# Routing of three mixture-of-experts layers: four rounds of reduce and mask replaced by an eight-maximum instruction, a threshold and a counted tie

## The edit

The four rounds are gone. For each of the 16 tiles of tokens one instruction writes the eight largest of `key` in falling order (`eight_best`); the sixteen carry no wait between them, only one behind the last. The fourth of the eight is a threshold: experts above it are chosen, and of those equal to it, counted in order of the experts by a scan that restarts at each token (`within`), as many as are still missing. For the slots, `pos + 1` is kept where `sel` is 1 and zero elsewhere, a second pass of sixteen such instructions sorts it, and the first four, less one, are the slots. So choice j of a token is now the one with the j-th highest slot, and no longer the j-th best score. The weights come from one comparison, one product and one sum over tiles of four times the full width. Layer 0 still uses `take_best` for its groups.

```diff
--- before.py
+++ after.py
@@ -230,7 +230,11 @@
         key = sp.sb("key", [P, NT, E])
         sel = sp.sb("sel", [P, NT, E])
         eq = sp.sb("eq", [P, NT, E])
-        hot = [sp.sb(f"hot{j}", [P, NT, E]) for j in range(K)]
+        hot = sp.sb("hot", [P, NT, K, E])
+        above = sp.sb("above", [P, NT, E])
+        within = sp.sb("within", [P, NT, E])
+        best = sp.sb("best", [P, NT, 8])
+        placed = sp.sb("placed", [P, NT, 8])
         tot = sp.sb("tot", [P, E, NT])
         keep = sp.sb("keep", [P, E, NT])
         upto = sp.sb("upto", [P, E, NT])
@@ -318,7 +322,33 @@
 
                     ch.link(nc.vector.tensor_scalar(sel[:, :, :], key[:, :, :], -2 * BIG, None, ALU.is_lt))
 
+                def eight_best(to, of):
+
+                    for t in range(NT):
+                        nc.vector.max(to[:, t, :], of[:, t, :]).then_inc(chain, 1)
+                    ch.count += NT
+                    dve.wait_ge(chain, ch.count)
+
+                def choose():
+
+                    eight_best(best, key)
+                    last = wide(best[:, :, K - 1:K], E)
+                    ch.link(nc.vector.tensor_tensor(above[:, :, :], key[:, :, :], last, ALU.is_gt))
+                    ch.link(nc.vector.tensor_tensor(eq[:, :, :], key[:, :, :], last, ALU.is_equal))
+                    ch.link(nc.vector.tensor_tensor_scan(over[:, :, :].rearrange("p t e -> p (t e)"),
+                                                         within[:, :, :].rearrange("p t e -> p (t e)"),
+                                                         eq[:, :, :].rearrange("p t e -> p (t e)"), 0.0, ALU.mult, ALU.add))
+                    ch.link(nc.vector.tensor_reduce(m1[:, :, 0], above[:, :, :], AX_X, ALU.add))
+                    ch.link(nc.vector.tensor_scalar(m1[:, :, 0], m1[:, :, 0], -1.0, float(K), ALU.mult, ALU.add))
+                    ch.link(nc.vector.tensor_tensor(over[:, :, :], over[:, :, :], wide(m1, E), ALU.is_le))
+                    ch.link(nc.vector.tensor_tensor(eq[:, :, :], eq[:, :, :], over[:, :, :], ALU.mult))
+                    ch.link(nc.vector.tensor_tensor(sel[:, :, :], above[:, :, :], eq[:, :, :], ALU.add))
+
                 dve.wait_ge(w_in, 16 * n_in)
+                nc.vector.memset(within[:, :, :], 1.0).then_inc(chain, 1)
+                ch.count += 1
+                dve.wait_ge(chain, ch.count)
+                ch.link(nc.vector.memset(within[:, :, 0:1], 0.0))
                 nc.vector.memset(keep[:, :, :], 1.0).then_inc(chain, 1)
                 ch.count += 1
                 dve.wait_ge(chain, ch.count)
@@ -343,7 +373,7 @@
                     kg = key[:, :, :].rearrange("p t (g e) -> p (t g) e", g=GR)
                     gg = gsel[:, :, :].rearrange("p t g -> p (t g)").unsqueeze(2).broadcast_to([P, NT * GR, E // GR])
                     ch.link(nc.vector.tensor_tensor(kg, kg, gg, ALU.add))
-                take_best(key, hot, sel, E)
+                choose()
                 dve.sem_inc(chosen, 1)
 
                 dve.wait_ge(ranked, 1)
@@ -379,9 +409,10 @@
                 ch.link(nc.vector.scalar_tensor_tensor(out=pos[:, :, :],
                                                        in0=begins_at.unsqueeze(1).broadcast_to([P, NT, E]), scalar=unit,
                                                        in1=pos[:, :, :], op0=ALU.mult, op1=ALU.add))
-                for j in range(K):
-                    ch.link(nc.vector.tensor_tensor(eq[:, :, :], hot[j][:, :, :], pos[:, :, :], ALU.mult))
-                    ch.link(nc.vector.tensor_reduce(where[:, :, j], eq[:, :, :], AX_X, ALU.add))
+                ch.link(nc.vector.scalar_tensor_tensor(out=key[:, :, :], in0=pos[:, :, :], scalar=1.0, in1=sel[:, :, :],
+                                                       op0=ALU.add, op1=ALU.mult))
+                eight_best(placed, key)
+                ch.link(nc.vector.tensor_scalar(where[:, :, :], placed[:, :, 0:K], -1.0, None, ALU.add))
                 ch.link(nc.vector.tensor_copy(slot_d[:, :, :], where[:, :, :]))
                 if cap:
                     ch.link(nc.vector.tensor_scalar(past[:, :, :], where[:, :, :], OOB, None, ALU.is_ge))
@@ -390,9 +421,13 @@
                 ch.link(nc.vector.tensor_copy(slot[:, :, :], where[:, :, :]))
 
                 dve.wait_ge(exped, 1)
-                for j in range(K):
-                    ch.link(nc.vector.tensor_tensor(eq[:, :, :], hot[j][:, :, :], ex[:, :, :], ALU.mult))
-                    ch.link(nc.vector.tensor_reduce(wt[:, :, j], eq[:, :, :], AX_X, ALU.add))
+                each = [P, NT, K, E]
+                ch.link(nc.vector.tensor_tensor(hot[:, :, :, :], key[:, :, :].unsqueeze(2).broadcast_to(each),
+                                                placed[:, :, 0:K].unsqueeze(3).broadcast_to(each), ALU.is_equal))
+                ch.link(nc.vector.tensor_tensor(hot[:, :, :, :], hot[:, :, :, :],
+                                                ex[:, :, :].unsqueeze(2).broadcast_to(each), ALU.mult))
+                ch.link(nc.vector.tensor_reduce(wt[:, :, :].rearrange("p t j -> p (t j)"),
+                                                hot[:, :, :, :].rearrange("p t j e -> p (t j) e"), AX_X, ALU.add))
                 if renorm:
                     ch.link(nc.vector.tensor_reduce(denom[:, :], wt[:, :, :], AX_X, ALU.add))
                 else:
```

## What the kernel has to compute

```python
logits = flat @ router_w.T
scores = jax.nn.softmax(logits, axis=-1)
_, topk_idx = jax.lax.top_k(logits + router_bias, K)          # K = 4, a tie goes to the lower expert
topk_w = jnp.take_along_axis(scores, topk_idx, axis=-1)
topk_w = topk_w / topk_w.sum(axis=-1, keepdims=True)
...
order = jnp.argsort(e_flat)                                   # tokens of one expert side by side
pos = jnp.arange(P) - starts[e_s]
slot = jnp.where(pos < CAP, pos, CAP)                         # layers 2 and 3: over the capacity, dropped
...
out = jnp.zeros_like(flat).at[tok_table.reshape(-1)].add((y * w_table[..., None]).reshape(-1, d))
```

## Baseline

| what | us |
|---|---|
| median of 3 runs (lowest, highest) | 2926.12 (2922.68, 2927.64) |
| the profiled execution, its own time | 2925.24 |
| its span in the profile | 2923.5 |
| TensorE busy, share of the span | 2296.0, 79% |
| VectorE busy, share of the span | 1591.0, 54% |
| ScalarE busy, share of the span | 1322.2, 45% |
| GpSimd busy, share of the span | 927.1, 32% |

### Profiler output for the unedited kernel

One profiled execution on the slowest core, in us unless ns is written; L12 is line 12 of the kernel. 1 busy time (PEld: TensorE's weight loads), 2 busy tenths in 40 slices (PEclk: granted clock), 3 DMA queues, 4 the chain that ended last, 5 costly groups with the idle time before them and its releaser, 6 DMA issues. The chain is left out here.

```text
span 2923.5 us, 40558 instructions
## 1 busy us (share of the span) xinstructions
PE 2296.0 (79%) x11552; PEld 1807.6 (62%) x11552; DVE 1591.0 (54%) x4140; ACT 1322.2 (45%) x4166; POOL 927.1 (32%) x1053
## 2 busy tenths in 40 slices
PE   3599989997469999999998973468991229999787
PEld 2477776665247777777787762456880217777666
DVE  3677762224346666776684235553334577766324
ACT  1355553331157666666674121464770105555321
POOL 0355550005233333333340000540007006555325
PEclk9999999997689999999999985788995559999788
DMA  5400012323300000000000100611543000000354
GB/s 211 164 25 25 25 38 89 93 89 116 123 0 1 1 1 1 1 1 1 1 1 28 48 25 2 252 54 45 161 147 103 16 15 23 5 1 1 122 164 140
DMA packets 95446, 172.41 MB, mean 59 GB/s; under 512 B 17875, under 2 KB 73135, under 8 KB 93625
## 3 DMA queue, kind: packets, MB, share of 16 engines
q1 hardware_dynamic: 76856, 126.47, 12.7%
q0 software_dynamic: 18432, 44.05, 4.8%
HBM read 111.76 MB, written 65.01 MB: 60 GB/s over the span
## 5 line engine op out<-in xcount | busy, mean ns | idle before, releaser
L1222 POOL TENSOR_TENSOR a_s<-a_s,a_rinv 128x128 f32<-128x128 f32 (+1 forms) x512 | 243.3, 505 | 263.5 <-DVE a_rinv L1398 259.5
L1349 ACT ACTIVATE a_s<-a_s,a_nmax 128x128 f32<-128x128 f32 (+1 forms) x512 | 227.7, 446 | 181.5 <-DVE a_nmax L1392 177.2
L851 POOL DMA_INDIRECT f_yg<-y,l_slot x128 | 126.3, 987 | 383.8 <-issue 366.6
L1789 POOL TENSOR_TENSOR a_rcos<-a_qk,a_cos 128x1280 f32<-128x1280 f32 x32 | 93.2, 2911 | 403.8 <-ACT a_qk L1963 403.8
L211 POOL DMA_INDIRECT xg<-all_xn,l_slot_d x192 | 194.0, 1011 | 39.3 <-issue 39.3
L605 DVE TENSOR_TENSOR e_hid<-e_gate,e_pG 128x128 f32<-128x128 f32 (+1 forms) x192 | 59.3, 309 | 234.5 <-ACT e_gate L580 234.5
L1288 PE MATMUL a_pv<-a_pT,a_v 128*128 128x256 f32 x512 | 161.1, 397 | 17.8 <-ACT a_pT L1359 17.8
L2063 DVE SCALAR_TENSOR_TENSOR a_s<-a_pS,all_cmask 128x384 f32<-128x384 f32 x128 | 71.4, 558 | 172.9 <-PE a_pS L1870 172.9
L1268 PE MATMUL a_ring<-a_kT,a_qT 128*128 128x256 f32 x512 | 163.4, 403 | 0.0
L1392 DVE TENSOR_REDUCE a_nmax<-a_s 128x1 f32<-128x128 f32 (+1 forms) x512 | 156.7, 348 | 8.8
L1388 DVE SCALAR_TENSOR_TENSOR a_s<-a_ring,all_cmask 128x384 f32<-128x384 f32 x256 | 139.9, 547 | 25.0 <-PE a_ring L1268 22.5
(11 more groups left out here) (289 smaller groups left out, 6481.5 us busy)
## 6 DMA issues: line engine op xcount, KB each, us to landing
e_xs<-xg SPq DMA_DIRECT2D x176, 128.0 KB, 2.2
y<-e_ys SPq DMA_DIRECT2D x176, 128.0 KB, 1.7
l_wres<-in_L_resident SPq DMA_DIRECT2D x3, 4224.0 KB
xg<-blank_zeros SPq DMA_DIRECT2D x4, 3072.0 KB
s_w<-in_L_bank SPq DMA_DIRECT2D x32, 384.0 KB, 4.0
l0e_wres<-in_L_resident SPq DMA_DIRECT2D x4, 2432.0 KB
f_w<-in_L_bank SPq DMA_DIRECT2D x16, 448.0 KB, 3.2
f_w<-in_L_shared SPq DMA_DIRECT2D x14, 448.0 KB, 3.7
```

The source lines that it names most:

```text
L851: nc.gpsimd.indirect_dma_start(out=yg[i % GR][:, :], out_offset=None, in_=y, in_offset=bass.IndirectOffsetOnAxis(ap=slot[:, t, j:j + 1], a ...
L1222: last = nc.gpsimd.tensor_tensor(rows, rows, rinv[:, h, t:t + 1].broadcast_to([P, hi - lo]), ALU.mult)
L1349: last = nc.scalar.activation(s[:, h % SLOTS, lo:hi], s[:, h % SLOTS, lo:hi], ACT.Exp, bias=nmax[:, h % SLOTS, t:t + 1], accum_out=rsum[:, ...
```

## Timing with the edit

Run time went down by 1.5%.

| | us (lowest to highest) | ratio to before, 95% interval |
|---|---|---|
| before, run beside it | 2924.4 (2915.54 to 2927.64) | |
| after | 2879.94 (2875.93 to 2884.22) | 0.9853 [0.9823, 0.9882] |
| before, on another occasion | 2921.38 (2915.64 to 2928.62) | |
| after, a second time, beside it | 2884.17 (2874.97 to 2889.53) | 0.987 [0.985, 0.9889] |

The kernel got 37 to 45 us faster. The profiled execution of after took 2883.78 us, 41.5 less than that of before.

What follows compares the result with a forecast made beforehand. VectorE alone was taken to set the three routing windows. Removing 99.0 us and adding 57.9 gave 41.1 us less, from 2925.2 to 2884.1; the range was 2877 to 2898.

Steps and rivals of the forecast that it cites:

- VectorE's chain alone sets the routings: Routings of layers 0, 2 and 3: VectorE alone sets their 161.87 us, and each microsecond saved moves all that follows.
- Removed widths, added elementwise work: Routings: 40 chained full-width instructions and one `sel` each go, 99.0 us; choice and slots add 17.1, scans 4.3, weights 24.1.
- The maxima: Routings: 96 eight-maxima overlap when issued without waits, sets of sixteen take 1.49, 1.76 and 2.29 us, 11.1 in all.
- Covered: `within` memsets hide in VectorE's wait for the logits; the new order of choices costs sends and gathers nothing.
- the maxima don't overlap: Rival for the routings' maxima: sets cost 22.4 us instead of 11.1, ending at 2895; chance 15%.
- Eight passes: Rival for the routings: each maximum works as eight reduces, 0.62, 0.75 and 1.02 us, ending at 2949; chance 3%.
- Hidden: Rival for the routings: something else ends after VectorE and holds the barrier, so no change, about 2925; chance 2%.
- Given back behind: Stages behind the routings: TensorE's clock might rise sooner or later; 4 us allowed either way, inside the likeliest case.

Runs made afterwards that it cites:

- layer 3 alone: The kernel before with only layer 3's routing taken from after; 2900.54 us, ratio 0.9928 to before.
- the first three variants: After with a wait behind each maximum (2895.66 us), with the treatment of ties left out (2868.6), and with slots and weights in four rounds as before (2896.12).
- the kernel in which each waits: After with a wait behind each of the 96 maxima instead of one behind each sixteen; 2895.66 us, ratio 0.9888 to before.
- the late kernel: After with the weights moved out of the routing, behind the barrier to the start of the attention stage; 2867.56 us, again 2865.9, ratios 0.9798 and 0.9799 to before.
- the fastest one: After with weights at the start of attention (layers 0, 2) or of the expert stage (layer 3), and fewer full-width instructions in the choice; 2856.88 us, ratio 0.9761.
- the spread kernel: After with weights done two tiles at a time in the attention blocks of layers 0 and 3, in layer 2 at attention's start; 2885.28 us, ratio 0.9869.

## Looking back

### Why the prediction was right

**The number.** 41.1 us less were forecast; the windows lost 42.0 and the profiled execution 41.5, and this is where the sum was tested. The medians fell by 44.5 and 37.2 us on the two occasions. That one of them lies within 1 us of the forecast of 2884 is luck, since the median repeats only to some 4 us.

**VectorE's chain alone sets the routings.** Right. What left the windows left the time, for all three together (42.0 and 41.5 in the profiled execution), for layer 3 alone (22.2 and 20.8), and, within the scatter, in the first three variants (12.05 us in the windows, 5 to 10 in the time; 16.6 and 15 to 20; 16.8 and 11 to 16, each against the two ratios of after).

**Removed widths, added elementwise work.** Right to a tenth of a microsecond. In layer 3 the choice behind the maxima runs from 2303.65 to 2312.47 + 1.22 + 0.03: 10.07 us, against six widths, a scan and a small instruction, 10.08. The three wide instructions of the weights took 4.43, 4.42 and 4.42; the sizes that no row showed, two operands broadcast over rows of 16 to 64, cost what other instructions over as many elements cost. The batch of weights does cost more than the rounds it replaces: 13.4 us against 10.06 in layer 3.

**The maxima.** The mechanism was right, the step a little too large: I counted the 8 written elements into it and got 0.086, 0.102 and 0.136 us; it is 0.077, 0.094 and 0.127, which is the line through statistic and aggregate by the elements read alone. Sets of 1.36, 1.63 and 2.16 with their pause, twice, make 10.3 us where I had 11.1. Those 0.8 us are most of what the windows fell below the forecast.

**Covered.** Right. The timeline of after in front of layer 2's routing:

```profile
1772.23 0.48 DVE L348 MEMSET r_within<- 128x512 f32 x1 [12.40 <-DMA r_blocks_of<-in_blocks_of]
...
1786.09 0.69 DVE L358 COPY r_lg<-r_plog 128x512 f32<-128x512 f32 x1 [12.38 <-PE r_plog L288]
```

After the memsets VectorE still waits 12.38 us for the logits. The new order of choices left the gathers of layer 2 as they were, but for the longest landing (4.7 us where it was 3.9); the view by source line of after, to be laid beside the earlier trace rows:

```profile
L529 POOL DMA_INDIRECT e_yg<-y,l_slot x64: 949/953/985, 2169.8 to 2249.7; - x64
...
DMA to landing us min/median/max: 2.6/2.7/4.7
```

The other gathers (946 ns in both, landing in 2.8 us before and 2.9 after, by the median) and the sends (1008 ns and 2.4 us in both) did not move either.

**The rivals.** That the maxima don't overlap: disproved by the durations and by the kernel in which each waits, which is what that rival describes. Its windows grew by 12.05 us where the rival has 11.3; that its median, 2895.66, meets the 2895 forecast for the rival is partly luck, since before ran 2 us slower on that occasion. The trace disagrees with the rule as I had applied it: starts 77 ns apart of instructions 160 ns long. That rule came from the Trainium skill ("VectorE: DVE Perf Modes", "The DRAIN you can't avoid"). The Trainium skill confines it on the same page ("Two Vector instructions with no wait between them"): an instruction is held until all earlier ones have finished when its tiles start in another group of 32 partitions than the tiles last read or written, or when the one in front of it reads a scalar operand and a tensor from different groups. All tiles here span the 128 partitions, so by that section the maxima are not held, and the trace agrees. I had quoted the first section without the second.

Eight passes: 0.077 to 0.127 us a step, far from 0.54. Hidden: no. The first load of the next stage still follows layer 0's routing, which ends at 85.25, in 1.3 us, as before:

```profile
86.58 0.33 SPq L1244 DMA_DIRECT2D a_wq<-in_L_wq  x1
```

**Given back behind**: the stages behind moved by -1.3, +0.3 and +1.6 us, inside the 4 allowed, and the granted clock in the three windows is that of before to 0.01.

One of these moves first looked like an effect of the change: layer 0's attention starts 10.15 us after the routing's last instruction before and only 8.0 after it in after. The kernel with layer 3 alone has the routing of before in layer 0. Its timeline there:

```profile
92.61 0.19 DVE L412 TENSOR_SCALAR l_table<-r_owner 1x80 int32<-1x80 f32 x1
97.54 0.36 SPq L1445 DMA_DIRECT2D a_heads<-in_heads  x1
...
99.85 3.06 PEld L1485 LDWEIGHTS a_ring<-a_xb,a_wk 128*128 128x128 f32 x8 [23.87 <-DMA a_heads<-in_heads]
```

2.3 us from the issue of that load to its use, where before needs 5.4 with the same routing (97.93 to 103.34) and the other kernels 2.1 to 5.8. So it is not the routing that sets it. What does stays open.

### What to carry to other kernels

Short instructions that write separate outputs should be issued in a row with one wait behind the last: a wait between each cost 12 us over 96 here. Work may leave a chain that sets the end even if the same engine has to do it later, but only into a place where that engine waits as long as the work lasts: of 14.6 us of weights 10.4 showed again at the start of the attention and 2.6 at the first product of the experts. Cut into eight pieces in a busy stage they took 39 us, most of them at addresses from a register, and that stage grew by 21.7. And a batch over a wider tile saves only the fixed cost of the instructions; count its elements first.

### What the runs showed of the hardware that was not expected

- Some instructions at an address from a register lasted longer. In the spread kernel's blocks the comparison over 512 elements took 0.91 us, in the last block at a fixed address 0.68; the two over 8 elements, on `l_past` and `l_wt`, took 0.91 and 0.53 against 0.17 and 0.17. Others didn't: `all_x` over 512 elements (L1480) takes 0.69 us either way. What tells them apart isn't shown. A block is 5.1 us by it instead of 3.1.
- The eight elements that a maximum writes add nothing to its step that these rows show: 0.077, 0.094 and 0.127 us are the line by the elements read.
- The first maximum of a set lasts some 19 ns longer than the others (178, 195 and 228 ns against 160, 176 and 209), as long as each does when each waits.
- The eight count matmuls of layer 3's routing follow 17.53 us in which TensorE was idle. The first four run at a granted clock of 0.50, the lower of the two levels, the last at 1.00. The windows of after, with the two stretches in the columns of the first fence:

```profile
2313.80:2317.30 3.50, 3.49 (x4) 1.51 (x5) 0.00 (x0) 0.00 (x0) 0.00 (x0) 0.50 0.00 0
2318.90:2319.90 1.00, 1.00 (x3) 0.18 (x1) 0.00 (x0) 0.00 (x0) 0.00 (x0) 1.00 0.00 0
```

The moment at which it rises differs from kernel to kernel. The same eight matmuls in the late kernel, in after and in the fastest one:

```profile
2300.04:2305.17 5.13, 5.11 (x8) 2.02 (x8) 0.00 (x0) 0.00 (x0) 0.00 (x0) 0.72 0.00 0
...
2313.80:2319.93 6.13, 6.10 (x8) 2.38 (x8) 0.00 (x0) 0.00 (x0) 0.00 (x0) 0.60 0.00 0
...
2298.91:2305.66 6.75, 6.74 (x8) 2.52 (x8) 0.00 (x0) 0.00 (x0) 0.00 (x0) 0.54 0.00 0
```

At mean granted clocks of 0.72, 0.60 and 0.54 they keep TensorE busy for 5.11, 6.10 and 6.74 us, and VectorE waited 5.26, 6.25 and 6.88 us for them. The leaner choice of the fastest kernel (1.5 us less in layer 3) therefore does not show in its third window. So 1.6 us of a window can come from the clock.
